# Nine unread matmuls in the loop's last step, and VectorE's second normalisation issued ahead of the local scores

## What was changed

Two edits. On VectorE, `normalise2(s - 3)` is issued before `window_scores(s - 1)` instead of behind it, in every step. On TensorE, step 16 gets nine more unread matmuls of 512 columns into bank 0 of the accumulators: four before the window context, two before the turning of the global probabilities, three behind it.

```diff
@@ VectorE @@
             for s in range(NT + 1):
+                if has(s - 3):
+                    normalise2(s - 3)
                 if has(s - 1):
                     window_scores(s - 1)
-                if has(s - 3):
-                    normalise2(s - 3)
                 if s == 2:
                     dve.wait_ge(pool_consts, 1)
@@ TensorE @@
                 if has(s - 2):
                     project_out(s - 2)
                 keep_busy(7, idle)
+                if s == NT:
+
+                    keep_busy(0, 4)
                 if has(s):
                     project_qk(s)
                 if has(s - 1):
...
                 if has(s):
                     project_v(s)
+                if s == NT:
+                    keep_busy(0, 2)
                 if has(s - 1):
                     turn_global_probs(s - 1)
                 keep_busy(7, idle)
+                if s == NT:
+                    keep_busy(0, 3)
                 if has(s):
                     score_windows(s)
                 if has(s - 1):
                     mix_global(s - 1)
```

## The program it belongs to

```python
def reference(x, Wq, bq, Wk, bk, Wv, bv, Wo, bo, gate_kernel, w0_kernel, w1_kernel, wo_kernel):
    x = x + attention(layernorm(x))     # row 0: over all 256 rows; rows 1.. : softmax in windows of 32
    h = layernorm(x)                    # x is "x1" here: the kernel normalises its rows, "XN"
    top_w, top_i = top_k(h @ gate_kernel, 2)
    w = zeros.at[top_i].set(softmax(top_w))
    mult = silu(h @ w0_kernel[e]) * (h @ w1_kernel[e])       # for each expert e
    return x + sum_e w[e] * (mult @ wo_kernel[e])
```

## The kernel as it stood

| what | value |
|---|---|
| median of 3 runs (lowest to highest) | 445.5 us (444.23 to 446.46) |
| the profiled execution's own time | 444.95 us |
| its span | 443.2 us |
| busy share of the span: PE, DVE, ACT, POOL | 94%, 69%, 58%, 58% |
| PE and DVE busy in 160 to 170 us, steps of the attention loop | 9.53 and 9.16 us of 10 |
| PE busy and granted clock in 190 to 200 us | 8.85 us of 10, 0.66 of full speed |
| granted clock in every other stretch of 10 us read from 120 to 250 us | 1.00 |
| PE idle before the window context of step 16 (at 188.67 us) | 1.18 us |
| PE idle before the global mix of step 16 (at 192.81 us), for ScalarE's copy | 0.37 us |
| expert blocks' loads from the row table, issue to landing, median | 2.6 us |
| step 16 / expert loop begin on PE, about | 185.7 us / 198.9 us |

### Profiler output for the unedited kernel

How to read it: one execution, slowest core, us unless ns; L and a number is a source line. 1 busy time by engine, 2 the same in 40 slices (tenths; PEclk the granted TensorE clock), 3 DMA queues, 4 the chain that set the end, 5 groups by cost and what they waited for, 6 DMA issues and landing times.

```text
span 443.2 us, 13092 instructions
## 1 busy us (share of the span) xinstructions
PE 417.2 (94%) x3676; PEld 340.4 (77%) x3676; DVE 307.7 (69%) x1436; ACT 255.7 (58%) x820; POOL 256.5 (58%) x319
## 2 busy tenths in 40 slices
PE   7889999999999999897999899999999999999993
PEld 3568887877777778765877677888888888888882
DVE  5468989898989898866677767556555555555552
ACT  3867777777677767414544444555555555555551
POOL 5033215576777767553677765566666666666565
PEclk9999999999999999979999999999999999999997
DMA  5935001111111111136345776765544444444310
GB/s 158 248 101 211 2 1 51 50 50 51 50 50 40 51 46 53 63 92 201 110 133 154 237 231 189 201 205 179 166 125 122 139 128 132 127 127 138 107 43 17
DMA packets 43727, 50.74 MB, mean 114 GB/s; under 512 B 7030, under 2 KB 38010, under 8 KB 43658
## 3 DMA queue, kind: packets, MB, share of 16 engines
q1 hardware_dynamic: 34986, 28.66, 24.3%
q0 software_dynamic: 8672, 21.25, 13.5%
HBM read 26.25 MB, written 24.82 MB: 115 GB/s over the span
## 4 chain that ended last, share of the span: by engine, by line
PE 51%; DVE 18%; issue 12%; DVEq 6%; POOL 4%; ACT 3%; SPq 2%; DMA 2%; POOLq 1%; ACTq 0%
PE F L1223 11%; PE F L1200 7%; PE F L1202 6%; PE F L1201 6%; PE F L1213 5%; PE F L1172 3%; DVE XP L696 3%; POOL out_dram L376 3%; DVE stats L656 2%; PE F L994 2%; PE F L1031 2%; DVE wmax L704 2%; DVEq L748 2%; DVE top_no L763 1%; DVEq L714 1%
## 5 line engine op out<-in xcount | busy, mean ns | idle before, releaser
L573 ACT ACTIVATE sil<-F 128x256 f32<-128x256 f32 x140 | 53.8, 384 | 109.9 <-PE F L1202 109.9
L883 DVE TENSOR_TENSOR hid<-sil,F 128x256 f32<-128x256 f32 x140 | 58.8, 420 | 79.8 <-ACT sil L573 79.8
L376 POOL DMA_INDIRECT high_rows<-xg x70 | 68.3, 975 | 41.1 <-issue 23.7
L1223 PE MATMUL F<-W,hT 128*128 x560 | 89.6, 283 | 1.5 <-ACT hT L583 0.9
L376 POOL DMA_INDIRECT out_dram<-xg x70 | 67.9, 970 | 39.6 <-issue 28.3
L1223 PEld LDWEIGHTS F<-W,hT 128*128 128x128 f32 x560 | 73.3, 191 | 3.9 <-issue 2.3
L365 POOL DMA_INDIRECT low_rows<-XP,dst x64 | 64.5, 1008 | 19.7 <-issue 18.4
L1200 PE MATMUL F<-W,x_hi 128*128 x140 | 67.5, 482 | 0.1
L1202 PE MATMUL F<-W,x_lo 128*128 x140 | 55.3, 395 | 0.0
L583 ACT ACTIVATE hT<-F 128x256 f32<-128x256 f32 x140 | 54.6, 390 | 1.3 <-PE F L1213 1.3
L1201 PE MATMUL F<-W,x_hi 128*128 x140 | 55.1, 394 | 0.0
(11 more groups left out here) (197 smaller groups left out, 815.1 us busy)
## 6 DMA issues: line engine op xcount, KB each, us to landing
xg<-low_rows SPq DMA_DIRECT2D x70, 130.0 KB, 2.6
xg<-high_rows SPq DMA_DIRECT2D x70, 130.0 KB, 2.1
XP<-_attn_hidden_states_dram SPq DMA_DIRECT2D x16, 256.0 KB, 5.2
W_in<-in_L_ffn_w_kernel_dram SPq DMA_DIRECT2D x2, 1024.0 KB, 8.0
low_rows<-pad_rows SPq DMA_DIRECT2D x9, 130.0 KB, 1.9
high_rows<-pad_rows SPq DMA_DIRECT2D x9, 130.0 KB, 2.3
high_rows<-xg POOLq DMA_INDIRECT x70, 2.8
out_dram<-xg POOLq DMA_INDIRECT x70, 2.3
```

The lines of the kernel that those rows point to most:

```text
L376: g.indirect_dma_start(to, bass.IndirectOffsetOnAxis(ap=xg[:, q, col:col + 1].bitcast(u32), axis=0), src, None, bounds_check=last, oob_is_ ...
L573: s_.activation(sil[:, b % NUP], up_bank(b)[:, 0:H], ACT.Silu).then_inc(sil_ready, 1)
L883: v.tensor_tensor(hid[:, b % NUP], sil[:, b % NUP], up_bank(b)[:, H:2 * H], ALU.mult).then_inc(hid_ready, 1)
L1223: last = mm(Y[:, 0:E], hT[:, b % 2, c * P:(c + 1) * P], w2_[:, bass.ds(expert * (HC * E) + c * E, E)], start=(c == 0), stop=(c == HC - 1))
```

## On the chip

Run time stayed within half a per cent, down by 0.41%.

The change takes 444.55 us (median of 19 runs, 443.51 to 447.2) where the kernel before, run beside it, takes 446.63 us (19 runs, 444.23 to 449.08). The ratio is 0.9959 with a 95% interval of 0.9941 to 0.9976: 0.4% faster, about 1.8 us by the ratio (2.1 us between the medians), where 4.0 us had been forecast.

A forecast was written before the change was run, and what follows sets the result against it. The prediction took VectorE to set the pace in the attention loop and TensorE to bound the expert loop, which keeps the shift. Gains of 2.5 + 0.5 + 1.0 = 4.0 us gave 441.5 us, range 439.5 to 444.8 us.

The forecast's parts named there:

- the larger of the two terms: VectorE's new order in the attention loop: filling waits for window scores was to gain 3.0 us, 2.5 plus 0.5.
- the smaller: Nine unread matmuls in step 16 were to hold TensorE's clock and gain about 1.0 us.
- the gap and how it is filled: Attention loop, 36 to 184 us: the normalisation issued first fills VectorE's waits for window scores, removing 2.5 us in five steps.
- in the other steps VectorE has no gap and the order changes nothing in the sum: Attention-loop steps without a wait for window scores: the new order on VectorE was to cost and gain nothing.
- the way to the other side: Clock falls anyway, uncovered matmuls take 2.3 us, moved normalisation meets GpSimd's work and loses its gain: near 447.5 us.
- the early gap: VectorE's 0.98 us wait at 34.8 us, where the scale comes later: filling it was to gain about 0.5 us.
- the clock: Step 16: held clock gives back 2.3 us, uncovered matmuls cost 1.15 less 0.37 us; net 1.5, capped near 1.0 us.
- The cap: End of step 16: the first block's load, issued at 195.0 us and about 3 us under way, limits gain to 1.0 us.

## Looking back

### Why the prediction was wrong

**The main cause.** The change gains 0.4% because nine unread matmuls keep TensorE's clock at 2.4 GHz in the last step of the attention loop. The new order on VectorE, from which three quarters of the forecast gain was to come, gives nothing: what it wins by filling waits, it loses in five steps in which the moved normalisation meets a subtraction that GpSimd does on the expert weights. The nine matmuls alone have a ratio of 0.9959 to the kernel before, the whole change 0.9959 too, the new order alone 1.0003. With the same change and the subtractions put into steps where they do not meet the normalisation, the kernel took 441.25 us, a ratio of 0.9865. The 444.55 us lie just inside the stated range of 439.5 to 444.8 us, and that is luck: the larger of the two terms gave nothing, and the smaller gave nearly twice what was counted.

**Right: the gap and how it is filled.** The forecast read 2.5 us of waits for the window scores in five steps, and that the normalisation, moved forward, would fill them. The trace after shows no such wait between 36 and 184 us. In steps 9, 11 and 13 the move gained more than the 0.2 to 0.6 us wait, 0.8 to 1.0 us a step, since the normalisation had met the subtraction there before (1.57 us each) and now runs ahead of it (1.12 us).

**The step that failed: "in the other steps VectorE has no gap and the order changes nothing in the sum".** It took the sum of VectorE's durations as fixed, whatever the order. It is not. In steps 8, 10, 12, 14 and 15 the four normalising instructions took 2.13 to 2.14 us instead of about 1.2 us, because they now start just ahead of the subtraction on GpSimd: 0.8 to 0.9 us lost in each, 4.5 us in all by the times at which VectorE adds the attention, against some 3.8 us gained in the others. At the end of the attention loop the kernel was 0.57 us behind, where 3.0 us ahead had been forecast. The row that gives it away stood in the trace before: in three steps the normalisation took 1.57 us instead of 1.13 us, with the subtraction of 1.27 us beside it, as here in step 9 of the kernel before:

```profile
102.18 1.27 POOL L370 TENSOR_TENSOR W<-W_in,W 128x512 fp32r<-128x512 f32 x1
102.81 1.57 DVE L696 SCALAR_TENSOR_TENSOR XP<-XP,mv,rstd 128x128 f32<-128x128 f32 x4
```

The forecast named such a meeting as the way to the other side, and gave it no term in the sum.

**What shows the cause.** Four kernels differ from another one only in when GpSimd subtracts. With the whole change and the subtractions put into other steps, the normalisation took 1.12 us in every step of the loop from step 7 on. Where the subtraction was moved behind the step's scatters, it met another small VectorE instruction, which went from 0.25 us to as much as 2.08 us; with the old order that kernel was 1% slower than before. And with the old order and the subtractions where they had helped, two in a step, the normalisation met both and took 2.58 us, a ratio of 1.0058. In the eight traces, from 30 to 200 us, every computing instruction of VectorE that took over 0.4 us longer than the median of its kind lay beside a subtraction. The Trainium skill, page "SBUF — State Buffer", section "SBUF: two separate sides", states that VectorE and GpSimd share one pair of ports to that memory as an exclusive lock, held for a whole instruction, and that a VectorE instruction with two inputs from it takes part, beside a GpSimd instruction that reads it. The traces agree: the normalisation takes its rows and its scale from that memory, and one of its four instructions took up to 1.36 us, about as long as one subtraction (1.27 to 1.36 us); in step 8 it began 0.14 us behind the subtraction and ended 0.15 us behind it.

**Mis-sized: the early gap.** The forecast counted 0.5 us in step 3. The times at which step 3 adds the attention differ by 0.11 us, no more than step 2's 0.10 us: VectorE first waited 0.48 us for the scale and later 0.24 us for ScalarE's window probabilities and 0.24 us for TensorE's output projection, 0.96 us in all where one wait of 0.98 us had been.

**Mis-sized the other way: the clock.** The nine matmuls were put at 1.0 us: 2.3 us given back by the clock, less the time of the five that no gap hides, capped by the first block's load. Alone they bring the first matmul of the expert loop from 203.12 to 201.35 us, 1.77 us. The cap was real, TensorE waited 0.61 us for that load, but the load landed about 2.5 us after its issue and not 3; and behind it ScalarE was free at once, where before it first had to finish the copy of the turned rows of the last tile but one, from 199.09 to 199.69 us. In the time the nine matmuls are worth about 1.8 us.

**Left open.** In the kernel with the whole change and the subtractions in other steps (441.25 us) the clock fell to 0.50 from 196 to 198 us, after TensorE had stood idle for 0.94 and 0.78 us at the first two blocks; in the change itself, with 0.40 and 0.79 us, it stayed at 1.00. Why was not tried. That kernel is 4.2 us faster than the change, but its expert loop begins only 1.59 us earlier; where the rest comes from is not shown.

### What to carry to other kernels

Before an instruction is moved on VectorE, look at what GpSimd does at the place where it will land: the durations in a list are not fixed when two engines exclude each other, and a row that is longer than its siblings shows the pair before any change is made. Here waits of up to 0.6 us, filled in five steps, were lost again by meetings of 0.9 us in five others. Where an edit has two parts, time each alone: here one made the whole gain, and the other hid a gain more than twice as large (4.2 us against 1.8 us), which came out when GpSimd's subtractions were put into other steps.

### What the runs showed of the hardware

- GpSimd's subtraction of 128x512 float32 (1.27 us) holds even short VectorE instructions with one tensor input: a cast of 128x8 that began with it took 1.29 us instead of 0.17 us, and a 64x64 product with a scalar took up to 2.08 us instead of 0.25 us. Of these 2.08 us, 0.7 us lie beside the issue of a scatter on GpSimd, in front of the subtraction; beside such an issue alone the product took 0.48 us.
- The Trainium skill, page "SBUF — State Buffer", section "SBUF: two separate sides", counts VectorE instructions in a mode that uses both ports among those that are held; that these two ran in such a mode no row here shows.
- VectorE instructions that read the accumulators (a 128x512 maximum, 0.67 to 0.69 us, and a 128x512 subtraction, 0.69 us) kept their times wherever they lay beside the same subtraction.
- Nine matmuls of 512 columns whose results nothing reads kept the granted clock at 1.00 from 192 to 200 us, where it had been 0.50 to 0.73. Before the clock fell, TensorE had stood idle for 1.18 us.
